# A fused graph layer on one core: the weighted sums of two graphs side by side, VectorE's second moments before the convolution's low half, that half's gate terms last

## The diff under test

On TensorE the weighted sum of graph 0 goes behind the transposes of oT, next to that of graph 1; that of graph 2 goes from between the ghn product and the transposes of graph 3 to a place behind the next group's first scores, next to that of graph 3. The nine gate matmuls on the convolution's half are ordered anew: the six that read c_hi first, for all three gates, and then the three that read c_lo. VectorE takes the second layer norm's moments ahead of c_lo, and normalises group t+2's first layer norm behind the second one instead of ahead of it. No operation is added or removed.

```diff
--- before.py
+++ after.py
@@ -882,20 +882,20 @@
                     dve.wait_ge(xr_in, t * 16 + 16)
                     V_.tensor_tensor(x2[:, q].rearrange("p b n -> p (b n)"), ps_wo,
                                      xr[:, :, :].rearrange("p b n -> p (b n)"), ALU.add).then_inc(x2_made, 1)
+                if has(t):
+                    groups(dve, x2_made, t)
+                    moments(x2[:, q], st2, mv2, stats2, moments2, t, 1)
                 if has(l):
                     groups(dve, c_hi_made, l)
                     groups(dve, gin_full, l - 1)
                     V_.scalar_tensor_tensor(c_lo[:, :], y[:, :], 0.0, c_hi[:, :].bitcast(F32),
                                             ALU.max, ALU.subtract).then_inc(c_lo_made, 1)
                 if has(t):
-                    groups(dve, x2_made, t)
-                    moments(x2[:, q], st2, mv2, stats2, moments2, t, 1)
-                if has(t + 2):
-                    normalise_1(t + 2, q)
-                if has(t):
                     groups(dve, rstd2_made, t)
                     groups(dve, h2T_full, t - 1)
                     normalise(xn2, x2[:, q], mv2, rstd2, xn2_made)
+                if has(t + 2):
+                    normalise_1(t + 2, q)
                 if has(l):
                     groups(dve, r_tanh_made, l)
                     V_.tensor_scalar(rz[:, 0], rz[:, 0], 0.5, 0.5, ALU.mult, ALU.add).then_inc(r_made, 1)
@@ -1145,12 +1145,12 @@
                     last.then_inc(dist_full, 1)
                 flip(1)
                 even_taps(5, EVEN_TAPS)
-                weigh(0)
                 if has(t - 2):
                     groups(pe, oT_made, t - 2)
                     groups(pe, edge_added, t, G)
                     groups(pe, x2_made, t - 1)
                     transposes(ps_outT, oT).then_inc(outT_full, 1)
+                weigh(0)
                 weigh(1)
                 flip(2)
                 if has(l):
@@ -1163,7 +1163,6 @@
                     groups(pe, edge_added, t, G)
                     groups(pe, ghn_made, l - 1)
                     three(ps_ghn, W_HN, h2T, True, True).then_inc(ghn_full, 1)
-                weigh(2)
                 flip(3)
                 if has(t):
                     groups(pe, rden_widened, t)
@@ -1179,6 +1178,7 @@
                     values(0)
                     setup(4, SU)
                 scores(p, 0, 1 - q)
+                weigh(2)
                 weigh(3)
                 pair_taps(6, EVEN_TAPS)
                 if has(t):
@@ -1198,10 +1198,14 @@
                     groups(pe, edge_added, t, G)
                     groups(pe, cand_made, l - 1)
                     three(ps_gin, W_IN1, n_parts, True, False)
+                    groups(pe, c_hi_made, l)
+                    gates = (ps_r, W_IR0, r_full), (ps_z, W_IZ0, z_full), (ps_gin, W_IN0, gin_full)
+                    for dst, weight, _ in gates:
+                        for w in W(weight):
+                            mm(dst, w, c_parts[0], start=False, stop=False)
                     groups(pe, c_lo_made, l)
-                    three(ps_r, W_IR0, c_parts, False, True).then_inc(r_full, 1)
-                    three(ps_z, W_IZ0, c_parts, False, True).then_inc(z_full, 1)
-                    three(ps_gin, W_IN0, c_parts, False, True).then_inc(gin_full, 1)
+                    for dst, weight, full in gates:
+                        mm(dst, W(weight)[0], c_parts[1], start=False, stop=True).then_inc(full, 1)
 
             run(pe, step)
```

## What the kernel has to compute

```python
h = relu(layernorm(x))
q, k, v = h @ W_q.T, h @ W_k.T, h @ W_v.T            # 8 heads of 16
scores = q k^T / 4 + edge * W_e;  masked where adj == 0
x = x + (softmax(scores) v) @ W_o.T
h = relu(layernorm(x)); xc = h^T
c = relu(bn2(conv17(relu(bn1(conv1(xc))))) + xc)^T     # x_conv
s = h @ w_se.T + b_se; A = exp(-|s_i - s_j|^2) * adj
n = A @ relu(h @ w_msg.T + b_msg)                      # x_nmp
gi = [c, n] @ w_ih.T + b_ih; gh = h @ w_hh.T + b_hh
r, z = sigmoid(gi_r + gh_r), sigmoid(gi_z + gh_z)
x = x + (1 - z) * tanh(gi_n + r * gh_n) + z * h
```

## Where the time went without the edit

| what | value |
|---|---|
| median of three runs | 645.75 us |
| the profiled execution, its span | 646.4 us, 644.6 us |
| TensorE busy | 590.4 us (92%) |
| ScalarE, GpSimd, VectorE busy | 484.0, 470.3, 462.7 us |
| stretch 300.0 to 335.6 us: TensorE, ScalarE, GpSimd, VectorE | 35.33, 29.73, 28.92, 28.36 us |
| granted TensorE clock there | 1.00 |

### One profiled run, no edit

How to read it: one execution, slowest core, us unless ns; L and a number is a source line. 1 busy time by engine, 2 the same in 40 slices (tenths; PEclk the granted TensorE clock), 3 DMA queues, 4 the chain that set the end, 5 groups by cost and what they waited for, 6 DMA issues and landing times. The chain is left out here.

```text
span 644.6 us, 14920 instructions
## 1 busy us (share of the span) xinstructions
PE 590.4 (92%) x4938; PEld 511.7 (79%) x4938; DVE 462.7 (72%) x951; ACT 484.0 (75%) x1550; POOL 470.3 (73%) x347
## 2 busy tenths in 40 slices
PE   2574799999999999999999999999999999999884
PEld 2453688988888888989888888988888888879783
DVE  2581579697878878787878888787878788775522
ACT  2474496978789796969787896969797888969431
POOL 6947167887969697878869696978879696953233
PEclk9857599999999999999999999999999999999997
DMA  5928182543627191735437281826345372700000
GB/s 180 222 68 168 33 192 43 160 103 119 129 98 163 33 219 42 175 70 156 101 114 135 88 173 33 197 64 170 75 146 100 114 130 73 174 17 19 2 18 16
DMA packets 51392, 69.79 MB, mean 108 GB/s; under 512 B 4523, under 2 KB 38852, under 8 KB 47140
## 3 DMA queue, kind: packets, MB, share of 16 engines
q1 hardware_dynamic: 51364, 69.44, 44.5%
HBM read 48.25 MB, written 20.97 MB: 107 GB/s over the span
## 5 line engine op out<-in xcount | busy, mean ns | idle before, releaser
L540 ACT ACTIVATE prob<-prob,minus_max 128x128 f32<-128x128 f32 x512 | 198.1, 395 | 20.6 <-DVE minus_max L792 20.6
L419 POOL TENSOR_TENSOR prob<-prob,neg 128x1024 f32<-128x1024 f32 x64 | 157.7, 2465 | 5.0
L415 POOL TENSOR_TENSOR prob<-adj_t,we 128x1024 f32<-128x1024 f32 x64 | 124.0, 1938 | 23.5 <-PE ps_t L1067 18.8
L540 ACT ACTIVATION_READ_ACCUMULATOR prob<-prob,minus_max 128x1 f32 x512 | 99.5, 194 | 0.0
L1027 PE MATMUL ps<-h_hi,w_hi 128*128 128x256 f32 (+1 forms) x272 | 81.8, 301 | 2.3 <-POOL h_lo L429 2.3
L750 DVE TENSOR_TENSOR prob<-ps_s,prob 128x1024 f32<-128x1024 f32 x48 | 57.8, 1205 | 35.9 <-PE ps_s L987 35.9
L792 DVE TENSOR_REDUCE minus_max<-prob 128x8 f32<-128x1024 f32 x64 | 77.7, 1215 | 1.1
L1027 PE MATMUL ps<-h_hi,w_lo 128*128 128x256 f32 (+1 forms) x272 | 78.0, 287 | 0.0
L1027 PE MATMUL ps<-h_lo,w_hi 128*128 128x256 f32 (+1 forms) x272 | 78.0, 287 | 0.0
L551 ACT ACTIVATE probT<-ps_t 128x512 f32<-128x512 f32 x128 | 68.9, 593 | 11.1 <-PE ps_t L1067 11.1
L1067 PE MATMUL ps_t<-ident,prob 128*128 128x128 f32 x512 | 71.4, 284 | 0.0
(11 more groups left out here) (204 smaller groups left out, 1626.2 us busy)
## 6 DMA issues: line engine op xcount, KB each, us to landing
Q<-qk_dram SPq DMA_DIRECT2D x64, 256.0 KB, 4.8
qk_dram<-q_split SPq DMA_DIRECT2D x16, 512.0 KB, 2.8
qk_dram<-k_split SPq DMA_DIRECT2D x16, 512.0 KB, 3.5
K<-qk_dram SPq DMA_DIRECT2D x32, 256.0 KB, 7.2
K<-qk_dram SPq DMA_DIRECT2D x64, 128.0 KB, 7.8
xt<-in_x_dram SPq DMA_DIRECT2D x16, 256.0 KB, 4.6
adj_t<-in_adj_dram SPq DMA_DIRECT2D x16, 256.0 KB, 2.7
xr<-in_x_dram SPq DMA_DIRECT2D x16, 256.0 KB, 2.7
```

The costliest lines, as they stand in the source:

```text
L415: gp.tensor_tensor(prob[:, b], adj_t[:, parity, b].unsqueeze(1).broadcast_to([P, H, P]), we[:, :].unsqueeze(2).broadcast_to([P, H, P]), AL ...
L419: gp.tensor_tensor(prob[:, b], prob[:, b], neg[:, b].unsqueeze(1).broadcast_to([P, H, P]), ALU.add).then_inc(edge_made, 1)
L540: last = nc.scalar.activation(prob[:, b, h], prob[:, b, h], ACT.Exp, bias=minus_max[:, b, h:h + 1], accum_out=sums[:, b, h:h + 1])
```

## A guess before measuring

The prediction took TensorE to bound the steady steps; 0.2 + 0.05 + 0.2 = 0.45 us a step, over about 13 full steps 6 us, less a little for new waits, gave 640.5 us, range 635.5 to 645.0.

## On the chip

Faster: a run takes 0.92% less time than it did.

The changed kernel takes 640.08 us (median of four runs, 638.71 to 640.49), beside 645.5 us for the kernel before (also four runs). The ratio is 0.9908, 95% interval 0.9886 to 0.993: faster by 0.9%.

What follows compares the result with a forecast made beforehand.

Steps and rivals of the forecast that it cites:

- TensorE bounds the steady steps: Steady steps: TensorE busy 35.33 of 35.6 us at full granted clock, no other engine over 29.8 us.
- A joined pair saves 0.2 us: TensorE, graphs 2 and 3: two weighted sums back to back save about 0.2 us, as nothing else waits there.
- The pair of graphs 0 and 1 gives 0.05 us: TensorE, graphs 0 and 1: joining mostly lengthens the wait for ScalarE's copies, so only 0.05 us is gained.
- The wait for the second layer norm: TensorE's transposes of the second layer norm: its group comes about 1.1 us earlier, taking away a 0.2 us wait.
- Less a little for new waits: Whole kernel: a small unsized deduction from the 6 us total gain, for waits the change newly creates.
- The way to the slower side: Gate r about 0.9 us later pushes ScalarE's tanh onto the next step; TensorE delayed 0.4 us, about 648 us; slower 0.09.
- the forecast gain of 0.45 us a step: Steady steps: sum of 0.2, 0.05 and 0.2 us, over about 13 full steps 6 us.

## Review

### Why the prediction hit the time, and which of its terms were wrong

The main cause is a pair of edits: the joined weighted sums shorten TensorE's own sequence, by 0.48 us a step for graphs 2 and 3, and the earlier moments of the second layer norm keep that from becoming a wait. With the sums alone moved, the kernel took 646.39 us beside 646.2 (ratio 1.0004), and TensorE waited 0.61 to 0.77 us a step for the layer norm. With all but the sums it took 650.2 us (1.0071): the first 13 steps as long as before, 463.4 us against 463.1, and the end 2.4 us longer. With sums and moments and nothing else it took 635.96 beside 647.28 (0.9827), which is more than the whole change brought (0.9908). So the other two edits, the later normalising of group t+2 and the new order of the gate matmuls, together lost time. The traces say the same: from TensorE's first dist product (the product for |s_i - s_j|^2, one in every step) to the end, the kernel with sums and moments alone takes 543.3 us, the changed kernel 547.3 and the kernel before 555.2.

- **TensorE bounds the steady steps: right.** It is busy 35.46 us of a step of 35.73 before and 34.77 of 34.98 after, at a granted clock of 1.00.
- **A joined pair saves 0.2 us: too small for graphs 2 and 3.** It was worked out from two score blocks back to back, 1.11 us against twice 0.66. Measured, the stretch with these sums fell from 6.07 to 5.59 us, 0.48 us, in the changed kernel and with the sums alone moved. The joined block itself took 1.12 us, as forecast; the estimate left out what lies around it. The matmul ahead of graph 2's sum was followed after 0.33 us before, and after 0.23 us once whole-array transposes stood there (0.10 us); these transposes then took 0.87 us in place of 0.93; and from the next group's scores to the W_o product it takes 2.86 us with both sums, where it was 2.59 with one, so the second sum costs 0.27 us in place of about 0.60. The Trainium skill, page TensorEngine Tiling (Array Packing), section Key Properties, says that a change of tiling mode drains TensorE; the 0.33 against 0.23 us agrees with that.
- **The pair of graphs 0 and 1 gives 0.05 us, since ScalarE's copies end just in time: right about the limit, too small in the changed kernel.** There the stretch fell by 0.26 us, and putting graph 0's sum back lengthened the steps by 0.17 us. With the sums alone moved, and with sums and moments alone, the same stretch took 4.31 us, as long as before (4.32), and every second step had a wait of 0.15 to 0.19 us for the copies. A likely reading, which no run tested by itself, is that the changed kernel reaches this place later, since it loses time ahead of the odd taps, and so gives the copies more time: part of the gain here is that loss come back.
- **The wait for the second layer norm, 0.2 us, goes away: right in size (0.62 to 0.44 us), wrong about the margin.** The forecast had it 1.1 us earlier. From the start of x2 to the end of the normalising it is 5.63 us before and 4.88 after, 0.75 us. GpSimd's small addition ahead of rstd took 0.56 us in place of 0.21 while VectorE made c_lo. The greater error is that the layer norm was booked as a term of 0.2 us of its own; with sums that come 0.5 us sooner it decides whether there is any gain at all.
- **"Less a little for new waits": too little.** TensorE loses 0.12 us ahead of the message bias and 0.26 us ahead of the odd taps in one kind of step, 0.28 and 0.22 in the other. Gate r's affine step sits behind the normalising of group t+2, so r*ghn, cand, tanh and the low half of h1 are late. With that normalising alone put back ahead, the stretch from the message bias to the odd taps went from 1.35 to 1.16 us, though a collision of VectorE and GpSimd cost more than this elsewhere (642.02 us in all); with the old gate order alone it stayed at 1.35; with both as before it is 1.08.
- **The way to the slower side, a later gate r that delays the next step through ScalarE's tanh: it did not come that way.** With the old gate order alone put back, the steady steps were the same to 0.01 us. It cost in the last two steps and the drain, which is what follows the last dist product: 93.21 us against 90.85. There nothing covers the chain from r to the last output, and the prediction had no term for that. In the four traces with the new gate order the drain takes 25.8 us, in the four with the old order 24.9, whatever else was changed.

So the forecast gain of 0.45 us a step stood against 0.68 measured (35.59 to 34.91). Over the first 13 steps of the two traces that is 9.0 us in place of 6. What was too low there was made up by what wasn't counted: the last two steps and the drain took 1.1 us more than before (93.21 against 92.10), and the stretch ahead of the first dist product 1.5 us more (90.92 against 89.41). Misses of opposite sign met at 640 us; that the time was hit so closely is luck.

What stays open: the earlier moments were not run alone, so their worth without the joined sums isn't known. The part ahead of the first dist product varied between 88.1 and 90.9 us over the eight profiles without following the edits. TensorE, busy for only 13.2 and 12.4 us of the first 30, had a granted clock of 1.2 GHz there for 44.4 us in the kernel before and for 51.2 in the changed one, which goes with the longer opening; but the shortest opening had 47.8 us of it, so the clock alone doesn't explain the spread.

### What to carry to other kernels

A seam taken out of the bounding engine is worth what the next input to arrive allows: look for the latest input behind it, and move that first. Count a block's price from start to start with its neighbours, since what a switch of array shape costs lies outside the block's own row. And judge a new order of results by the drain too: where the pipeline runs empty, a result that comes later lengthens the kernel by nearly all of its delay.

### What the runs showed of the hardware

GpSimd, first in the kernel before, then in the changed kernel:

```profile
318.57 2.39 POOL L419 TENSOR_TENSOR prob<-prob,neg 128x1024 f32<-128x1024 f32 x1
```

```profile
315.86 2.41 POOL L419 TENSOR_TENSOR prob<-prob,neg 128x1024 f32<-128x1024 f32 x1
318.44 0.56 POOL L409 TENSOR_TENSOR ve<-mv,eps_t 128x4 f32<-128x4 f32 x1 [0.17 <-DVE mv L713]
...
322.74 1.68 POOL L478 TENSOR_TENSOR late<-ghn,late 128x512 f32<-128x512 f32 x1 [2.65 <-issue]
```

VectorE and GpSimd lengthen each other's operations, and a shift of a few tenths of a microsecond decides which of them pays. A VectorE affine step of 0.42 us took 1.54 us when GpSimd's 1.27 us product had started 0.02 us earlier. In the changed kernel, where three such steps ran back to back, they kept 0.42 us and the product took 1.68. c_lo took 1.28 us while GpSimd was in its 2.4 us addition and 0.66 us once it began as that addition ended. The Trainium skill, page SBUF — State Buffer, section SBUF: two separate sides, says that the port pair which VectorE and GpSimd share is an exclusive lock held for a whole instruction by whichever starts first, where VectorE's operation is in a two-port mode, or has two inputs in SBUF against a GpSimd operation that reads SBUF. The step of 1.54 us agrees with such a lock: it is about the product's 1.27 us with most of its own 0.42 behind it.
